# Centred attention vectors, an earlier gelu and later mask work in a graph attention kernel

### What is the reference?

```python
h = relu(layernorm(x))                                   # no gamma, beta
for l in range(3):                                       # D = 256
    si, sj = h @ attn_w[l, :D], h @ attn_w[l, D:]
    scores = leaky(si[:, :, None] + sj[:, None, :] + attn_b[l])   # slope 0.2
    attn = softmax(where(adj + eye > 0, scores, -inf), axis=-1)
    h1 = layernorm(h + attn @ h) * g1[l] + beta1[l]
    ff = gelu(h1 @ W1[l] + b1[l]) @ W2[l] + b2[l]        # 256 -> 1024 -> 256
    h = layernorm(h1 + ff) * g2[l] + beta2[l]
x = x + h
# last layer: relu(layernorm(x)), Wh = h @ W, attention with a softmax over axis 1
x = x + leaky(attention @ Wh)
```

### Which lines change?

The attention vectors of layers 1 and 2 have their mean taken off once, in the setup, so that the product needs no correction by the mean; the bias of both sides is gathered in one column and added to s_i alone, in `neighbour_max`. The two scaled copies of s_j are made behind the columns that TensorE waits for, under a semaphore of their own. In the last slot of a pair the diagonal of the last layer's mask (`final_mask`) is written after `neighbour_max` and not before it. ScalarE does gelu 6 ahead of the input's apply and of the mask copy, and GpSimd its rests 5 and 6 ahead of the residual's shift. In the slots whose next attention is not of layer 0, TensorE transposes the residual of the first 128 tokens ahead of `up` 2.

```diff
@@ TensorE, down() and start_of()
-                        residual(n, side, c)
+                        if c not in turned:
+                            residual(n, side, c)
...
-                if s.attend and s.layer_a == 0 and not s.begins:
+                soon = s.attend and s.layer_a == 0 and not s.begins
+                if soon:
                     scores_row(n + 1)
+                else:
+                    residual(n, side, 0)
                 up(n, layer, 2)
                 up(n, layer, 3)
-                down(n, side, layer, 0, s.late[0] if s.late is not None else None, s.masks_in)
+                down(n, side, layer, 0, s.late[0] if s.late is not None else None, s.masks_in, (0,) if not soon else ())
@@ ScalarE, pair_body()
                     gelu(n, layer, 5)
+                    gelu(n, layer, 6)
                     if s.prepare is not None:
                         input_apply(s.prepare, s.side)
                     if s.keep is not None:
                         keep_mask(*s.keep)
-                    gelu(n, layer, 6)
@@ VectorE, neighbour_max() and bounded_scores()
-            def neighbour_max(n, side):
-
-                dve.tensor_scalar(s_j8[:, :], s_j, 1.0 - SLOPE, None, ALU.mult)
-                dve.tensor_scalar(s_j2[:, :], s_j, SLOPE, None, ALU.mult)
+            def neighbour_max(n, side, layer):
+
+                if layer > 0:
+                    dve.tensor_scalar(s_i, s_i, bias_col[:, 0, layer:layer + 1], None, ALU.add)
                 dve.wait_ge(sj_bc.sem, sj_bc.at(n))
...
                 dve.scalar_tensor_tensor(out=low[:, :], in0=s_i, scalar=SLOPE, in1=top[:, :],
                                          op0=ALU.mult, op1=ALU.subtract).then_inc(row_chain.sem, 1)
+                dve.tensor_scalar(s_j8[:, :], s_j, 1.0 - SLOPE, None, ALU.mult)
+                dve.tensor_scalar(s_j2[:, :], s_j, SLOPE, None, ALU.mult).then_inc(sj_scaled.sem, 1)

             def bounded_scores(n, side, graph_before=None):
+                dve.wait_ge(sj_scaled.sem, sj_scaled.at(n))
@@ VectorE, ff_norm()
-                    for t in (1, 0):
-                        last = dve.scalar_tensor_tensor(out=raw_dots[:, t, :], in0=mean[:, :],
-                                                        scalar=minus_sum[:, t, layer:layer + 1],
-                                                        in1=raw_dots[:, t, :], op0=ALU.mult, op1=ALU.add)
-                    last.then_inc(dots_ready.sem, 1)
-                    dve.wait_ge(dots_ready.sem, dots_ready.at(turn, 1))
-                    dve.tensor_tensor(raw_dots[:, :, :], raw_dots[:, :, :],
+                    dve.tensor_tensor(s_both[:, :, :], raw_dots[:, :, :],
                                       rstd[:, :].rearrange("p (o c) -> p o c", o=1).broadcast_to([P, 2, NC]),
-                                      ALU.mult).then_inc(dots_ready.sem, 1)
-                    dve.wait_ge(dots_ready.sem, dots_ready.at(turn, 2))
-                    dve.tensor_tensor(s_both[:, :, :], raw_dots[:, :, :],
-                                      bias_col[:, :, layer:layer + 1].broadcast_to([P, 2, NC]),
-                                      ALU.add).then_inc(s_ready.sem, 1)
+                                      ALU.mult).then_inc(s_ready.sem, 1)
@@ VectorE, attention_vectors(), in the setup
-                    step(dve.tensor_scalar(junk[:, 0:D], attn_row[:, l, t, :], -1.0, 0.0, ALU.mult, ALU.add,
-                                           accum_out=minus_sum[:, t, l:l + 1]))
+                    step(dve.tensor_scalar(junk[:, 0:D], attn_row[:, l, t, :], -1.0 / D, 0.0, ALU.mult, ALU.add,
+                                           accum_out=minus_mean[:, t, l:l + 1]))
+                    step(dve.tensor_scalar(attn_row[:, l, t, :], attn_row[:, l, t, :], minus_mean[:, t, l:l + 1], None,
+                                           ALU.add))
@@ VectorE, pair_body()
-                    if s.side == 1 and s.layer == LAST:
-                        final_mask(pair * 2 + 1, 1)
-                    neighbour_max(n + 1, other)
+                    neighbour_max(n + 1, other, s.layer_a)
...
                         if s.prepare is not None and s.side == 1:
+                            final_mask(pair * 2 + 1, 1)
                             prepare_masks(s.prepare, 1, (0,))
                         gelu_rest(n, 3)
@@ GpSimd, pair_body()
+                    gelu_rest(n, 5)
+                    gelu_rest(n, 6)
                     if s.layer == LAST:
                         residual_shift(pair, s.side)
-                    gelu_rest(n, 5)
-                    gelu_rest(n, 6)
```

More of the change, by code:

```diff
@@ L108, in gnn_program @@
         per_layer = vec_all[:, VECS:VECS + 6 * LAYERS].rearrange("p (k l) -> p k l", l=LAYERS)
-        bias_col, minus_sum = per_layer[:, 0:2, :], per_layer[:, 2:4, :]
+        bias_col, minus_mean = per_layer[:, 0:2, :], per_layer[:, 2:4, :]
         both_col = per_layer[:, 4:6, :].rearrange("p k l -> p (k l)").rearrange("p (l k) -> p l k", l=LAYERS)
@@ L158, in gnn_program @@
         max_ready = sem("max_ready")
+        sj_scaled = sem("sj_scaled")
         row_chain = sem("row_chain", 3)
@@ L185, in gnn_program @@
         ln2_apply = sem("ln2_apply", 2)
-        dots_ready = sem("dots_ready", 2)
         dots_done = [sem(f"dots_done{b}") for b in range(2)]
@@ L228, in gnn_program @@
             weight_loads.append((W2[l].rearrange("(k p) f -> p k f", p=P), w2_hi[:, l], w2_lo[:, l], FC, D))
-        SETUP = 6 * (LAYERS - 1) + 2 * KC
+        SETUP = 8 * (LAYERS - 1) + 2 * KC
         SMALL = 9
@@ L471, in residual, with down @@
                               start=(c % 2 == 0 and k == 0), stop=False, is_transpose=True, skip_group_check=True)
-            def down(n, side, layer, f, rows_of=None, masks_of=None):
+            def down(n, side, layer, f, rows_of=None, masks_of=None, turned=()):
                 by, turn = lo_turn(f)
@@ L1003, in ff_norm @@
                 if scores is not None:
-                    step_next, layer, turn = scores
-                    for t in (1, 0):
-                        last = dve.scalar_tensor_tensor(out=raw_dots[:, t, :], in0=mean[:, :],
-                                                        scalar=minus_sum[:, t, layer:layer + 1],
-                                                        in1=raw_dots[:, t, :], op0=ALU.mult, op1=ALU.add)
-                    last.then_inc(dots_ready.sem, 1)
-                    dve.wait_ge(dots_ready.sem, dots_ready.at(turn, 1))
-                    dve.tensor_tensor(raw_dots[:, :, :], raw_dots[:, :, :],
-                                      rstd[:, :].rearrange("p (o c) -> p o c", o=1).broadcast_to([P, 2, NC]),
-                                      ALU.mult).then_inc(dots_ready.sem, 1)
-                    dve.wait_ge(dots_ready.sem, dots_ready.at(turn, 2))
-                    dve.tensor_tensor(s_both[:, :, :], raw_dots[:, :, :],
-                                      bias_col[:, :, layer:layer + 1].broadcast_to([P, 2, NC]),
-                                      ALU.add).then_inc(s_ready.sem, 1)
+                    step_next = scores[0]
+                    dve.tensor_tensor(s_both[:, :, :], raw_dots[:, :, :],
+                                      rstd[:, :].rearrange("p (o c) -> p o c", o=1).broadcast_to([P, 2, NC]),
+                                      ALU.mult).then_inc(s_ready.sem, 1)
                     dve.wait_ge(s_ready.sem, s_ready.at(step_next))
@@ L1102, in _ @@
             layer_scores(0, 0, 0)
-            neighbour_max(0, 0)
+            neighbour_max(0, 0, 0)
             count = [0]
@@ L1114, in attention_vectors @@
                     step(dve.tensor_tensor_reduce(junk[:, 0:D], attn_row[:, l, t, :], beta2_row[:, l - 1, :], 1.0,
-                                                  bias_col[:, 0, l:l + 1] if t == 0 else 0.0, ALU.mult, ALU.add,
-                                                  bias_col[:, t, l:l + 1]))
+                                                  bias_col[:, t, l:l + 1], ALU.mult, ALU.add,
+                                                  bias_col[:, 1 - t, l:l + 1]))
                     step(dve.tensor_tensor(attn_row[:, l, t, :], attn_row[:, l, t, :], g2_row[:, l - 1, :], ALU.mult))
-                    step(dve.tensor_scalar(junk[:, 0:D], attn_row[:, l, t, :], -1.0, 0.0, ALU.mult, ALU.add,
-                                           accum_out=minus_sum[:, t, l:l + 1]))
+                    step(dve.tensor_scalar(junk[:, 0:D], attn_row[:, l, t, :], -1.0 / D, 0.0, ALU.mult, ALU.add,
+                                           accum_out=minus_mean[:, t, l:l + 1]))
+                    step(dve.tensor_scalar(attn_row[:, l, t, :], attn_row[:, l, t, :], minus_mean[:, t, l:l + 1], None,
+                                           ALU.add))
             def projected_vectors():
```

### Where does the old version spend its time?

How to read it: one execution, slowest core, us unless ns; L and a number is a source line. 1 busy time by engine, 2 the same in 40 slices (tenths; PEclk the granted TensorE clock), 3 DMA queues, 4 the chain that set the end, 5 groups by cost and what they waited for, 6 DMA issues and landing times.

```text
span 2124.5 us, 30899 instructions
## 1 busy us (share of the span) xinstructions
PE 1907.7 (90%) x11009; PEld 1618.6 (76%) x11009; DVE 1637.2 (77%) x4980; ACT 1254.6 (59%) x1948; POOL 880.9 (41%) x703
## 2 busy tenths in 40 slices
PE   3888899998998989999899998999899898999995
PEld 2777777787787877778778777777787787777874
DVE  6778887688777887878878688777886678876765
ACT  3555566566666565665665655656556666565662
POOL 2345453335433444333534344433443334533351
PEclk9999999999999999999999999999999999999998
DMA  4000100010000110001100001000100011000100
GB/s 159 21 30 21 60 11 21 1 40 31 11 21 1 40 41 1 21 1 41 40 1 21 11 35 35 1 21 21 50 11 15 7 39 32 11 11 1 31 1 20
DMA packets 40626, 52.34 MB, mean 25 GB/s; under 512 B 2926, under 2 KB 30872, under 8 KB 40472
## 3 DMA queue, kind: packets, MB, share of 16 engines
q1 hardware_dynamic: 40472, 50.37, 7.3%
HBM read 41.97 MB, written 8.39 MB: 24 GB/s over the span
## 4 chain that ended last, share of the span: by engine, by line
PE 42%; DVE 35%; POOL 9%; ACT 8%; issue 7%; DMA 0%; DVEq 0%; POOLq 0%; ACTq 0%
PE acc L423 11%; PE acc L489 9%; PE ps_u L462 7%; PE acc L526 5%; DVE probs L910 4%; POOL columns L1236 4%; PE acc L508 3%; PE ps_t L386 2%; POOL probs L1276 2%; DVE junk L983 2%; DVE probs L1049 2%; DVE columns L992 2%; DVE junk L881 2%; DVE probs L1053 2%; DVE stats L970 2%
## 5 line engine op out<-in xcount | busy, mean ns | idle before, releaser
L489 PE MATMUL acc<-w_hi,gelu_hi 128*128 128x256 f32 x1536 | 475.7, 310 | 0.0
L702 ACT ACTIVATE g_full<-ps_u,vec_all 128x512 f32<-128x512 f32 x384 | 259.1, 687 | 348.8 <-PE ps_u L462 186.6
L1270 POOL TENSOR_TENSOR gelu_lo<-g_full,gelu_hi 128x512 fp32r<-128x512 f32 x240 | 312.9, 1308 | 320.9 <-ACT gelu_hi L710 260.6
L489 PE MATMUL acc<-w_lo,gelu_hi 128*128 128x256 f32 x1536 | 437.7, 285 | 0.0
L489 PE MATMUL acc<-w_hi,gelu_lo 128*128 128x256 f32 x1536 | 437.5, 285 | 0.0
L423 PE MATMUL acc<-x_nat,probs 128*128 128x257 f32 x1536 | 374.8, 393 | 34.1 <-ACT probs L677 22.8
L423 PEld LDWEIGHTS acc<-x_nat,probs 128*128 128x128 f32 x1536 | 279.4, 191 | 127.2 <-ACT probs L677 42.9
L1236 POOL TENSOR_TENSOR columns<-columns 128x4 f32<-128x4 f32 x128 | 136.0, 1063 | 533.2 <-DVE columns L842 533.2
L489 PEld LDWEIGHTS acc<-w_hi,gelu_hi 128*128 128x128 f32 x1536 | 298.7, 194 | 4.9
L489 PEld LDWEIGHTS acc<-w_lo,gelu_hi 128*128 128x128 f32 x1536 | 298.5, 194 | 5.1
L489 PEld LDWEIGHTS acc<-w_hi,gelu_lo 128*128 128x128 f32 x1536 | 295.9, 193 | 0.0
(11 more groups left out here) (129 smaller groups left out, 3703.3 us busy)
## 6 DMA issues: line engine op xcount, KB each, us to landing
adj_in<-adj_dram SPq DMA_DIRECT2D x64, 256.0 KB, 2.7
x_nat<-x_dram SPq DMA_DIRECT2D x16, 512.0 KB, 5.2
x_res<-x_dram SPq DMA_DIRECT2D x16, 512.0 KB, 4.2
out_dram<-x_res SPq DMA_DIRECT2D x64, 128.0 KB, 1.7
x_res<-L_gnn_W_dram SPq DMA_DIRECT2D x5, 1024.0 KB, 5.6
mask_g<-L_gnn_W_dram SPq DMA_DIRECT2D x1, 1024.0 KB, 12.3
attn_row<-L_gnn_attn_w_dram SPq DMA_DIRECT2D x1, 512.0 KB
g_row<-L_gnn_g_dram SPq DMA_DIRECT2D x1, 384.0 KB
```

The source lines that it names most:

```text
L489: last = pe.matmul(acc[side][c // 2][:, cols:cols + D], h[:, r, tok], w[:, layer, f, :], start=False, stop=(f == FC - 1 and i == 2), skip_ ...
L702: full = act.activation(g_full[:, f % 2, :], ps_u[f % 2][:, :], ACT.Gelu, bias=b1_col[:, layer, f:f + 1])
L1270: pool.tensor_tensor(gelu_lo[:, f % RING, :], g_full[:, f % 2, :], gelu_hi[:, f % RING, :].bitcast(F32), ALU.subtract).then_inc(lo_done[0] ...
```

### What were the times without the change?

| | |
|---|---|
| time, median of 3 | 2128.69 us (2128.28 to 2129.1) |
| profiled execution, its own time | 2126.3 us |
| its span | 2124.5 us |
| granted TensorE clock, mean | 0.969 of full speed |
| TensorE busy | 1907.7 us, 90% |
| VectorE busy | 1637.2 us, 77% |
| ScalarE busy | 1254.6 us, 59% |
| GpSimd busy | 880.9 us, 41% |
| L1006, one step of the mean correction (VectorE) | x64, mean 526 ns |
| L1011, times rstd (VectorE) | x32, mean 1157 ns |
| L1015, plus bias (VectorE) | x32, mean 739 ns |
| L877 and L878, the two scaled copies of s_j (VectorE) | x48 each, means 437 and 368 ns |

### What happened to the run time?

Change in run time: -3.2%.

The changed kernel took 2059.55 us (median; 2058.1 to 2060.88) against 2128.49 us of the kernel before in the same comparison: 0.9677 of it, 95% interval 0.9662 to 0.9692, so 69 us less. The prediction was 2064 us.

What follows compares the result with a forecast made beforehand. TensorE, busy 90% of the span, was taken to bound the kernel. Gains of 62, 21 and 12 us summed to 95 us, less a third about 65 us, giving 2064 us, range 2032 to 2094.

Steps and rivals of the forecast that it cites:

- The product's chain: In 18 slots, two correction steps and the bias, 2.6 us, leave the chain to s_both, ending TensorE's waits, 34.7 us.
- The slow clock: After each of the 18 waits for s_both TensorE runs slow; without them 1.5 us a wait returns, 27 us in all.
- The bound columns: In a pair's last slot, mask diagonal and s_j copy leave the chain ahead: some 3 us, seven times, 21 us.
- The normed tokens: In seven slots GpSimd's root no longer comes after a late gelu rest: 1.7 us each, 12 us in all.
- The discount: A third off the 95 us of gains, for new TensorE waits and worse meetings with GpSimd, leaving about 65 us.
- The other side: New s_i add and moved copies cost about 1.1 us each per slot before scores: about 2140 us; chance slower 0.02.

### Why was the prediction right in time and where its steps missed?

The change made the kernel 69 us faster, 2128.49 to 2059.55 us, where about 65 were forecast. The main cause is the centring of the attention vectors: alone on the kernel before, it took off 58 us (2070.29 us, ratio 0.9729). It ended all 18 waits of TensorE for VectorE's attention product, 34.7 us, and halved the time that TensorE spent at the lower clock. Some 10 of the 58 us are the bias: with it put back into the chain the kernel took 2079.19 us.

**The product's chain.** The prediction said that TensorE's 18 waits for s_both (the tile of s_i and s_j that VectorE makes from the product), 34.7 us, would end, since two correction steps and the bias leave the chain ahead of it, and that 27 us of slow TensorE behind them would come back: 62 us. With the centring alone the 18 waits ended and the time fell by 58 us. The step holds, but the chain got shorter by more than was summed: 3.7 us instead of 2.6. Before, three of its four small operations ran beside a GpSimd operation and lasted until that ended, among them the scaling by rstd, 1.18 us for a 128x8 tile. It stayed in the kernel, and was priced as staying at that; now it comes first, 0.01 us ahead of the GpSimd operation, and takes 0.16 us. The Trainium skill, SBUF — State Buffer, in "SBUF: two separate sides", says that a VectorE operation with two SBUF inputs and a GpSimd operation that reads SBUF take one shared pair of ports in turn, whole instructions at a time, whoever starts first. The trace agrees for the scaling: it ended 0.03 us after the GpSimd operation when it started behind it, and took 0.16 us when it started ahead. The start does not tell it everywhere: the first correction step of the kernel before is recorded 0.02 us ahead of its GpSimd operation and still took 1.32 us, until that one ended. Starts this close do not show who had the ports first.

The surplus over the 1.9 us wait was not lost either. With the bias put back into the chain, TensorE still had no wait there, and the kernel took some 10 us more than with the centring alone (ratio 0.9778 against 0.9729). A part of it is TensorE's wait for the last layer's input, 11.0 against 5.5 us, as VectorE came later to what that layer needs; another is in the fifth slots, where five of eight ran at a clock of 0.96 again. So a chain of VectorE can be worth shortening past the point where the wait behind it is zero.

**The slow clock.** The prediction put it at 1.5 us behind each of the 18 waits, 27 us. With the centring alone, TensorE's time at 1.2 GHz fell from 132 to 66 us. From the second pair on, the third slots gained 2.9 us on average for a wait of 1.9, and the fifth (second to seventh pair) 3.8: 1.0 and 1.9 us behind the wait, in the mean about the estimate.

In the fifth slots what came on top of the wait is mostly the clock. Three fifth slots of the kernel before (stretch: length, TensorE busy (matmuls recorded), granted clock, DMA share, GB/s):

```profile
474.50:515.10 40.60, 34.98 (x223) 1.00 0.08 26
729.80:771.70 41.90, 36.26 (x223) 0.96 0.11 35
1240.30:1283.70 43.40, 37.76 (x222) 0.92 0.11 33
```

With the centring alone such a slot took 38.4 us, so 2.2 us less than the one at full clock and 3.5 to 5.0 us less than the others. In the third slots it is another wait: three of them ran at 1.00 in the kernel before and took 43.9 us, the others of the second to eighth pair 43.9 to 44.3, and all took 41.1 with the centring alone. The three at full clock had also waited 1.3 us each for the last layer's input, 0.6 us with the centring alone; those at the lower clock had not: TensorE was busy 1.5 us longer in them and idle 1.2 us less. With gelu 6 and rest 6 moved alone the third slots ran at 1.00 as well, still took 43.9 us, and that wait was 9.8 us in all against 4.9. So a slow stretch ahead of such a wait costs little, and the estimate came out by luck in the third slots. In the same way some 26 us of slow time went when on VectorE only the copies of s_j and the mask's diagonal were moved, and the kernel got no faster: less time at the lower clock is no gain by itself.

**The bound columns.** This step failed. The prediction gave 21 us for the end of TensorE's wait for the two bound columns in the sixth slots, on the ground that the mask's diagonal and a copy of s_j leave the chain ahead. With these two moved alone the wait ended, and the time was 2127.15 against 2128.61 us, a ratio of 0.9994 whose interval (0.9984 to 1.0003) holds no difference: 18.1 us of waiting for the columns went, and 24.8 us for exps, normed rows and gelu_lo came. VectorE has the same work to do ahead of the scores, and there it costs more: in the changed kernel the diagonal's four operations took 2.17 us behind the columns, 1.13 before. The next rows of a sixth slot of the changed kernel, from the timeline, show it:

```profile
1003.03 1.26 POOL L1244 TENSOR_TENSOR normed<-normed,g_row 128x512 f32<-128x512 f32 x1
1003.08 1.24 DVE L898 TENSOR_SCALAR columns<-s_both 128x4 f32<-128x4 f32 x1
...
1004.30 2.17 DVE L1036 SCALAR_TENSOR_TENSOR mask_g<-ident_b,diag_mask,mask_t 128x128 bf16<-128x128 bf16 x4
1004.37 1.42 POOL L1250 TENSOR_TENSOR x_res<-x_res,normed 128x512 f32<-128x512 f32 x1
...
1007.43 0.69 DVE L967 TENSOR_TENSOR gelu_lo<-g_full,gelu_hi 128x512 fp32r<-128x512 f32 x1
1008.04 2.06 DVE L917 SCALAR_TENSOR_TENSOR probs<-ps_t,columns,low_sb 128x512 f32<-128x512 f32 x3
```

The columns were ready at 1003.16 and their low row was copied by 1004.93, but the scores (L917) began at 1008.04. In this slot TensorE did not wait for the columns and waited 1.1 us for gelu_lo and 2.0 us for normed rows instead. In the changed kernel the mask's new place is even likely to cost: with the mask alone put back ahead, it took 2052.95 us (ratio 0.9654 against 0.9677; the two intervals overlap a little).

**The normed tokens.** The prediction gave 12 us to seven fifth slots, since the reciprocal root that the normed tokens need no longer stands behind a late gelu rest. The mechanism was right and the term was mis-sized: with gelu 6 and rests 5 and 6 moved alone the kernel took 2104.24 us, 24 less. TensorE's wait for the normed tokens fell by 12.6 us. This term had left out the slow clock: TensorE's slow time fell from 132 to 72 us, and the fifth slots in mid-run, most of them at 0.92 or 0.96 of the clock before, ran at 1.00. They took 39.0 us each, 1.6 us less than the one that had run at 1.00 before, and 2.9 to 4.5 us less than the others.

**The discount.** A third was taken off the 95 us of gains, for waits that would come up elsewhere. The size was about right, the reason only in part. The parts alone sum to 58 + 24 + 1.5 - 3.5, about 80 us, and the whole gives 69. Most of this is in the fifth slots: the centring alone took 27.9 us off them, gelu 6 and the rests alone 19.8, and the changed kernel 40.4, so 7 us less than the sum. Each of the two parts alone frees 60 to 66 us of slow time, and the changed kernel 78: the lower clock of a slot can be given back only once. Waits elsewhere came too, in the sixth slots. They got 7.6 us longer in all with the centring alone and 11.3 in the changed kernel, 1.1 and 1.6 us a slot. VectorE begins them further behind TensorE: its statistics started 1.1 us after TensorE's first `up` matmul in most of them before, 2.4 us in the changed kernel. But they did so 2.4 us behind with gelu 6 and the rests moved alone as well, and there the sixth slots got only 0.9 us longer in all, so that this start is the cause is not shown.

**The other side.** The new add on s_i and the moved copies were feared as 1.1 us each in every slot. The add does meet GpSimd at times (11 of 32 took 1.1 to 1.2 us, the others 0.2), and of the moved copies the first did in seven of 48 slots (1.2 us). What this costs was not measured apart; with only the copies and the mask's diagonal moved the kernel took no longer than before.

### What carries over to other kernels?

Count a chain of small VectorE operations beside a busy GpSimd in GpSimd operations, not by the width of the tiles: here four of them took three GpSimd operations, 3.8 us, taking one away can be worth a whole one (1.2 us), and one that falls on the change from one GpSimd operation to the next may run free (0.16 and 0.21 us here). Work moved from ahead of one wait to ahead of the next one on the same engine gains nothing by itself; look at when the following product of that engine is due, and at what it runs beside in its new place. And price a wait of TensorE with the slow clock behind it, once, over all the waits that share it, and only where no other wait behind takes the slow stretch up.

### What did the runs show of the hardware that was not expected?

VectorE operations on 128x4 and 128x8 tiles that take 0.16 to 0.22 us when free took 1.1 to 1.2 us when they began after a GpSimd operation on 128x512 f32 tiles, with two inputs (the scaling, 1.18 us) or with one (the copy of s_j in the changed kernel, 1.24 us), and ended with it to within 0.05 us. One that was recorded 0.02 us ahead of the GpSimd operation, the first correction step of the kernel before, took 1.32 us in the same way, while the scaling of the changed kernel, recorded 0.01 us ahead, took 0.16 us in all 32 slots. An operation that read one input from PSUM, the attention product of L990, kept its 0.41 us beside GpSimd in the same trace.

The lower clock did not stand at every wait of one length: with gelu 6 and rest 6 moved alone, a third slot with the 1.9 us wait showed 1.00, and the fourth behind it, 44.8 us long instead of 43.7, showed 0.96. With only the copies of s_j and the mask's diagonal moved, the sixth slots from the third pair on ran at 1.00 and took 39.2 to 39.3 us, where at 0.96 they had taken 38.9 to 39.2. What decides when the clock falls no run here settles.
